# Two attention and two feed-forward layers on 8 cores: from whole layers with split products to batch-by-batch layers with float32 attention

## What was changed

The kernel is written anew around batches. Every layer is done for batch 0 and then for batch 1, and one program for each engine lays parts of one batch's next layer between parts of the other batch's present one. In both attentions scores, values and projections, as well as the keys, values and queries of attention 1, the mixture's logits and the key and value products of attention 0, are single float32 products; the queries of attention 0 and the feed-forward keep three fp32r passes, now on 256 columns. A head's 77 keys stay whole: a step of attention 0 is four heads of one batch, with even and odd heads in the upper and lower 64 rows of the array, and a step of attention 1 is eight heads of 128 tokens, on groups of 32 rows, with values in groups of 32 output columns. The host packs and transposes the inputs, context included, so that each load is one plain copy; `W_q` comes in pieces of 256 KB and 768 KB. `stay_warm` is gone but for 18 products at the start. The core of the diff:

```diff
...
-            def scores(t, b):
-                n = B * t + b
-                pe.wait_ge(q_ready, t + 1)
-                if t == 0:
-                    pe.wait_ge(keys_ready, b + 1)
-                    pe.wait_ge(c_ready, 1)
-                at_least(pe, ex_ready, n - 1)
-                for q in range(NC):
-                    out = s_bank[n % 2][:, q * PAIR:(q + 1) * PAIR]
-                    if q == 0:
-                        nc.tensor.matmul(out, ident16[:, :], causal16[:, :], start=True, stop=False)
-                    at = (b * NC + q) * P
-                    last = nc.tensor.matmul(out, qT[t % 2][:, at:at + P], keys[b][:, :, :], start=q > 0, stop=True)
-                last.then_inc(s_psum, 1)
-            def weigh_values(t):
-                h, k = divmod(t, GROUP)
-                pe.wait_ge(pt_lo, tail_unit(h) + 1)
-                if t == 0:
-                    pe.wait_ge(vals_ready, 4 * B)
-                if out_bank(t) is o_bank:
-                    at_least(pe, ot_lo, t)
-                else:
-                    pe.wait_ge(q_ready, HP)
-                    pe.wait_ge(ex_ready, B * HP)
-                for b in range(B):
-                    out, cols = out_bank(t)[:, b * N:(b + 1) * N], slice(b * N, (b + 1) * N)
-                    for n, (a, c) in enumerate(PASSES):
-                        nc.tensor.matmul(out, vmain[b][a][:, :], pT[t % PTS][c][:, cols], start=n == 0, stop=False)
-                    for n, (a, c) in enumerate(PASSES):
-                        last = nc.tensor.matmul(out, vtail[b][a][0:TAILS, k, :], tailT[h][c][0:TAILS, cols],
-                                                start=False, stop=n == 2)
-                last.then_inc(pv_done, 1)
-            def project(t, batches):
-                pe.wait_ge(ot_lo, t + 1)
-                pe.wait_ge(wo_ready, t * PIECES // HP + 1)
-                for b in batches:
-                    if t == 0:
-                        nc.tensor.matmul(p_bank[b][:, :], zero16[:, 0:P], zero16[:, :], start=True, stop=False)
-                    for q in range(NC):
-                        at = (b * NC + q) * P
-                        for n, (a, c) in enumerate(PASSES):
-                            last = nc.tensor.matmul(p_bank[b][:, q * D:(q + 1) * D], oT[t % OTS][a][:, at:at + P], wo[c][:, t, :],
-                                                    start=False, stop=t == HP - 1 and q == NC - 1 and n == 2)
-                if t < GROUP or t == HP - 1:
-                    last.then_inc(proj_done, 1)
...
+class Attention0:
+    GROUPS = H // 4
+    STEPS = B * GROUPS
+    RING = 3
...
+    def queries(self, pe, s):
+        b, g = divmod(s, self.GROUPS)
+        at_least(pe, self.q_ready, s)
+        pe.wait_ge(self.wq_ready, g + 1)
+        for k in range(DC):
+            if g == 0:
+                pe.wait_ge(self.xt_lo, DC * b + k + 1)
+        for i in range(2):
+            at = (2 * g + i) * P
+            for n, (k, (a, e)) in enumerate((k, ab) for k in range(DC) for ab in PASSES):
+                last = self.nc.tensor.matmul(self.q_bank[:, i * N:(i + 1) * N], self.wq[a][:, k, at:at + P], self.xT[b][e][:, k, :],
+                                             start=n == 0, stop=n == 2 * DC + 1)
+        last.then_inc(self.q_psum, 1)
+    def scores(self, pe, s):
+        b = s // self.GROUPS
+        pe.wait_ge(self.q_ready, s + 1)
+        if s == 0:
+            pe.wait_ge(self.st.prologue.key_done, 1)
+            pe.wait_ge(self.st.prologue.val_done, 1)
+            pe.wait_ge(self.mask_ready, 2)
+        for h in range(2):
+            at_least(pe, self.ex_ready, 2 * (s - 1) + h + 1)
+            self.nc.tensor.matmul(self.s_bank[h][:, 0:2 * SK], self.ident16[:, :], self.causal16[:, :], start=True, stop=True)
+        for n, (q, i) in enumerate((q, i) for q in range(NC) for i in range(2)):
+            for h in range(2):
+                rows = slice(h * DK0, (h + 1) * DK0)
+                last = self.nc.tensor.matmul(self.s_bank[h][:, n * SK:(n + 1) * SK], self.qT[s % 2][rows, i, q * P:(q + 1) * P],
+                                             self.st.key0[rows, b * SK:(b + 1) * SK], start=False, stop=True, skip_group_check=True)
+                if n == 3:
+                    last.then_inc(self.s_psum, 1)
+    def transpose_p(self, pe, s):
+        for h in range(2):
+            pe.wait_ge(self.p_ready, 2 * s + h + 1)
+            at_least(pe, (self.pt_even, self.pt_odd)[h], s)
+            if s == 0:
+                pe.wait_ge(self.xt_lo, DC * B)
+            for i in range(2):
+                for q in range(NC):
+                    last = self.nc.tensor.transpose(self.t_bank[h][0:SK, i * N + q * P:i * N + (q + 1) * P], self.prob[s % 2][:, h, 2 * q + i, :],
+                                                    self.st.early["ident"])
+            last.then_inc(self.t_psum, 1)
+    def weigh_values(self, pe, s):
+        b = s // self.GROUPS
+        at_least(pe, self.ot_ready, s)
+        pe.wait_ge(self.pt_even, s + 1)
+        pe.wait_ge(self.pt_odd, s + 1)
+        for h in range(2):
+            last = self.nc.tensor.matmul(self.o_bank[h * DK0:(h + 1) * DK0, :], self.st.val0[0:SK, b * DK0:(b + 1) * DK0], self.pT[s % 2][0:SK, h, :],
+                                         start=True, stop=True)
+        last.then_inc(self.pv_done, 1)
+    def project(self, pe, s):
+        b, g = divmod(s, self.GROUPS)
+        pe.wait_ge(self.ot_ready, s + 1)
+        if s == 0:
+            pe.wait_ge(self.st.wo_in, 16)
+        if s == self.GROUPS:
+            pe.wait_ge(self.st.slots.done, 1)
+        for i in range(2):
+            for q in range(NC):
+                last = self.nc.tensor.matmul(self.p_bank[b][:, q * D:(q + 1) * D], self.oT[s % 2][:, i, q * P:(q + 1) * P], self.wo[:, 2 * g + i, :],
+                                             start=g == 0 and i == 0 and q == 0, stop=g == self.GROUPS - 1 and i == 1, skip_group_check=True)
+        last.then_inc(self.proj_done, 1)
...
+    def weigh(self, pool, s, h):
+        pool.wait_ge(self.inv_ready, 2 * s + h + 1)
+        at_least(pool, self.t_psum, 2 * (s - 2) + h + 1)
+        self.nc.gpsimd.tensor_tensor(self.prob[s % 2][:, h, :, :], self.ex[s % self.RING][:, h, :, :],
+                                     self.rinv[s % self.RING][:, h, :].unsqueeze(2).to_broadcast([P, 4, SK]), ALU.mult).then_inc(self.p_ready, 1)
...
+    def up(self, pe, u):
+        b, p = divmod(u, FC // 2)
+        if p == 0:
+            pe.wait_ge(self.xt_lo, b + 1)
+        if u == 0:
+            pe.wait_ge(self.w1_ready, DC)
+            pe.wait_ge(self.st.att0.q_ready, Attention0.STEPS)
+        if u == 1:
+            pe.wait_ge(self.st.att0.ex_ready, 2 * Attention0.STEPS)
+        at_least(pe, self.h_lo, u - 2)
+        for j in range(2):
+            t = 2 * p + j
+            for n, (k, (a, e)) in enumerate((k, ab) for k in range(DC) for ab in PASSES):
+                last = self.nc.tensor.matmul(self.h_bank[u % 3][:, j * N:(j + 1) * N], self.w1[a][:, k, t * P:(t + 1) * P], self.xT[b][e][:, k, :],
+                                             start=n == 0, stop=n == 2 * DC + 1)
+        last.then_inc(self.h_psum, 1)
...
-                    pe.wait_ge(q_lo, DC * b + c + 1)
-                at_least(pe, ex_ready, n - BANKS + 1)
-                out = s_bank[n % BANKS][:, 0:2 * PAIR]
-                at = (b * NC + q) * P
-                nc.tensor.matmul(out, st.pos[:, q * P:(q + 1) * P], st.bias_rows[:, 4 * g:4 * g + 4, :], start=True, stop=False)
-                for k, (a, e) in enumerate(PASSES):
-                    last = nc.tensor.matmul(out, qT[a][:, c, at:at + P], st.keys[b][e][:, 4 * g:4 * g + 4, :], start=False, stop=k == 2)
-                last.then_inc(s_psum, 1)
...
+    def scores(self, pe, m):
+        b, q, g = m // 4, m // 2 % 2, m % 2
+        if m % 4 == 0:
+            pe.wait_ge(self.q_ready, b + 1)
+        if m == 0:
+            pe.wait_ge(self.st.prologue.keys1_ready, B)
+            pe.wait_ge(self.st.prologue.bias_ready, 2)
+        at_least(pe, self.ex_ready, 2 * self.step_before(m) + 2)
+        tok = slice(q * P, (q + 1) * P)
+        for j in range(2):
+            at = 32 * (2 * g + j)
+            self.nc.tensor.matmul(self.banks_of(m)[j][:, 0:4 * SK], self.st.pos[at:at + 4, tok], self.st.bias_rows[at:at + 4, :, :], start=True, stop=True)
+        for c in range(DC):
+            for j in range(2):
+                at = 32 * (2 * g + j)
+                last = self.nc.tensor.matmul(self.banks_of(m)[j][:, c * 2 * SK:(c + 1) * 2 * SK], self.qT[b][at:at + 32, c, tok],
+                                             self.st.keys1[b][at:at + 32, c, :, :], start=False, stop=True, skip_group_check=True)
+                if c == DC - 1:
+                    last.then_inc(self.s_psum, 1)
+    def weigh_values(self, pe, b, q):
+        m = 4 * b + 2 * q
+        pe.wait_ge(self.pt_even, m + 2)
+        pe.wait_ge(self.pt_odd, m + 2)
+        if m == 0:
```

(214 more changed lines are left out.)

2416 lines of the change are left out of this document (956 added, 1460 removed).

## The program it belongs to

```python
# x: (16, 256, 256); ctx: (16, 77, 256); everything float32
x = x + attention0(layernorm(x), ctx)   # 16 query heads of 64, one shared key and value head, causal mask over 77 keys
x = x + gelu(layernorm(x) @ w1 + b1) @ w2 + b2        # 256 -> 1024 -> 256
x = x + attention1(layernorm(x), ctx)   # 16 heads of 16, logits + (i - j) * w_rel[head]
# soft mixture of 16 experts with 16 slots each
xn = layernorm(x) * gamma + beta
logits = unit(xn) * scale @ unit(mu)    # 256 tokens x 256 slots
slots = softmax_over_tokens(logits).T @ xn
slots = gelu(slots @ w1[e] + b1[e]) @ w2[e] + b2[e]
x = x + softmax_over_slots(logits) @ slots
```

## The kernel as it stood

| what | value |
|---|---|
| time, median of 3 (range) | 170.68 us (170.66 to 170.9) |
| span of the profiled execution, slowest core | 169.4 us |
| PE busy | 150.8 us (89%), 1110 matmuls |
| DVE busy | 113.6 us (67%) |
| ACT busy | 95.0 us (56%) |
| POOL busy | 82.7 us (49%) |
| granted TensorE clock, 0 to 15 us, 15 to 30 us, after | 0.93, 0.85, 1.00 |
| first query product of attention 0, by the chain | 16.0 us |
| last projection of attention 0 ends | 69.9 us |
| first full product of the feed-forward | 79.9 us |
| last residual sum of the feed-forward begins | 101.1 us |
| scores of attention 1 on the chain | 111.4 us |
| last residual sum of attention 1 | 141.1 us |

### Profiler output for the unedited kernel

One profiled execution on the slowest core, in us unless ns is written; L12 is line 12 of the kernel. 1 busy time (PEld: TensorE's weight loads), 2 busy tenths in 40 slices (PEclk: granted clock), 3 DMA queues, 4 the chain that ended last, 5 costly groups with the idle time before them and its releaser, 6 DMA issues.

```text
span 169.4 us, 3228 instructions; the slowest of 8 cores (166.4 to 169.4 us)
## 1 busy us (share of the span) xinstructions
PE 150.8 (89%) x1110; PEld 132.2 (78%) x1110; DVE 113.6 (67%) x272; ACT 95.0 (56%) x279; POOL 82.7 (49%) x140
## 2 busy tenths in 40 slices
PE   0959999989999999997999998979998999799973
PEld 0948777667789999996898998869986988687652
DVE  0287077889887549777645428787998499666652
ACT  3205278999994469222856440298999223475610
POOL 1040148899654692034499962739797425200000
PEclk9995699999999999999999999999999999999999
DMA  4896005000096000001360001982300000000003
GB/s 115 198 299 175 8 14 137 2 2 2 0 318 212 0 4 0 0 7 40 67 196 11 4 2 33 201 251 70 71 0 0 4 0 0 0 6 2 0 4 124
DMA packets 13845, 10.92 MB, mean 65 GB/s; under 512 B 6675, under 2 KB 12893, under 8 KB 13829
## 3 DMA queue, kind: packets, MB, share of 16 engines
q1 hardware_dynamic: 13285, 10.59, 22.7%
q10 hardware_dynamic: 544, 0.13, 0.3%
HBM read 9.42 MB, written 0.52 MB: 59 GB/s over the span
## 4 chain that ended last, share of the span: by engine, by line
PE 47%; DVE 19%; ACT 13%; POOL 7%; DMA 6%; issue 5%; SPq 1%; DVEq 0%; ACTq 0%; POOLq 0%
PE ffn_h_bank L1762 7%; DMA all_raw<-in_L_xattn_W_q 6%; PE ffn_o_bank L1777 6%; ACT att_ex L1468 6%; PE att_p_bank L505 4%; ACT att_ex L577 3%; DVE ffn_w_w_lo L642 3%; POOL att_prob L770 3%; PE att_s_bank L451 2%; PE att_o_bank L489 2%; PE att_o_bank L1416 2%; DVE all_stats L237 2%; PE att_q_bank L434 2%; PE att_o_bank L491 2%; DVE all_xn L258 2%
## 5 line engine op out<-in xcount | busy, mean ns | idle before, releaser
L770 POOL TENSOR_TENSOR att_prob<-att_ex,att_rinv 128x256 f32<-128x256 f32 x16 | 11.4, 714 | 11.1 <-DVE att_rinv L667 11.1
L246 POOL TENSOR_SCALAR all_var_eps<-all_mean_var 128x2 f32<-128x2 f32 x8 | 3.0, 369 | 27.3 <-DVE all_mean_var L241 27.3
L577 ACT ACTIVATE att_ex<-att_s_bank,att_mx 128x77 f32<-128x77 f32 x64 | 14.7, 351 | 1.3 <-DVE att_mx L656 1.3
L1616 POOL TENSOR_TENSOR att_prob<-att_ex,att_rinv 128x256 f32<-128x256 f32 x16 | 9.9, 618 | 6.9 <-DVE att_rinv L1542 6.9
L237 DVE BATCH_NORM_STATS2 all_stats<-all_x 128x6 f32<-128x256 f32 x16 | 6.0, 418 | 8.4 <-DMA all_x<-in_x 8.2
L451 PE MATMUL att_s_bank<-att_keys,att_qT 128*128 128x154 f32 x64 | 11.5, 305 | 0.0
L1880 DVE TENSOR_TENSOR ffn_hT_lo<-ffn_h_bank,ffn_hT_hi 128x512 fp32r<-128x512 f32 x8 | 5.3, 688 | 7.2 <-ACT ffn_hT_hi L1823 7.2
L661 DVE TENSOR_REDUCE att_rsum<-att_ex 128x4 f32<-128x308 f32 x16 | 7.6, 474 | 3.4 <-ACT att_ex L577 3.4
L505 PE MATMUL att_p_bank<-att_wo_hi,att_oT_hi 128*128 128x256 f32 x32 | 9.4, 294 | 0.2 <-DVE att_oT_lo L683 0.2
L656 DVE TENSOR_REDUCE att_mx<-att_s_bank 128x4 f32<-128x308 f32 x16 | 6.9, 466 | 3.9 <-PE att_s_bank L451 3.9
L505 PE MATMUL att_p_bank<-att_wo_lo,att_oT_hi 128*128 128x256 f32 x32 | 9.0, 282 | 0.0
(11 more groups left out here) (408 smaller groups left out, 577.3 us busy)
## 6 DMA issues: line engine op xcount, KB each, us to landing
all_raw<-in_L_ffn_w SPq DMA_DIRECT2D x3, 1024.0 KB, 8.4
all_raw<-in_L_xattn_W_q SPq DMA_DIRECT2D x1, 1024.0 KB, 10.7
all_raw<-in_L_xattn_W_o SPq DMA_DIRECT2D x1, 1024.0 KB, 12.9
all_raw<-in_L_ffn_w SPq DMA_DIRECT2D x2, 512.0 KB
all_x<-in_x SPq DMA_DIRECT2D x2, 256.0 KB, 6.7
all_xn<-in_L_xattn_w_kv SPq DMA_DIRECT2D x1, 512.0 KB, 3.8
out<-moe_y SPq DMA_DIRECT2D x4, 128.0 KB, 1.8
all_val_tail<-all_val SPq DMA_DIRECT2D x8, 52.0 KB
```

Of the source, the lines that this page charges most:

```text
L577: last = nc.scalar.activation(ex[n % RING][:, r, :], s_bank[n % 2][:, r * SK:(r + 1) * SK], ACT.Exp, bias=mx[n % 2][:, r:r + 1])
L770: nc.gpsimd.tensor_tensor(main, e[:, :, :, 0:MAIN], w.to_broadcast([P, NC, 2, MAIN]), ALU.mult).then_inc(p_ready, 1)
L1616: nc.gpsimd.tensor_tensor(main, e[:, :, 0:MAIN].rearrange("p (i h) k -> p i h k", i=2), w.to_broadcast([P, 4, MAIN]).rearrange("p (i h) k ...
```

## On the chip

The edit cost 21.8% of the run time.

The changed kernel is slower: 212.02 us median of five runs (207.81 to 216.91) against 170.9 us. The ratio is 1.2185, 95% interval 1.2059 to 1.231.

The account below looks back on a forecast made before the run. TensorE (89% busy) was taken to bound the stages, a serial chain of small steps the seams. Start -5, seams -7 and -7, mixtures -4 and attention 0 -2 gave -25 us: 146 us, range 136 to 158.

Parts of the forecast that it names:

- Attention 1 loses the three passes.: Attention 1: the three split passes go and values run on four tiles; no separate gain was given in the sum.
- the -7 us of the seam: Feed-forward's sum (101.1) to scores (111.4): 10 us, to shrink by 7 as batch 0 passes under batch 1's matmuls.
- Attention 0 remains about 52 us.: Attention 0: its 54 us become about 52 us, about 6.5 us a step, counted as -2 us.
- The start, -5 us.: First query product: a 256 KB weight piece behind a small packed load lets it start near 10.5 us, -5 us.
- The seams, -7, -7 and -4 us.: Attention 0 to feed-forward -7 us, feed-forward to attention 1's scores -7, one mixture passing under attention 1 -4 net.
- The tiles overlap or not.: Both attentions: without row and column tile overlap, 7 us return for attention 0's values, 4 for its scores, 8 for attention 1.
- the rival to the forecast: Whole kernel: tiles do not overlap, and exposed second mixture with lowered clock returns 9 us: about 174 us; slower at 0.09.
- The rival's other way of slower: Second mixture: exposed, with a TensorE clock lowered by its gaps, it returns another 9 us; slower overall at 0.09.

## Afterwards

### Why the prediction was wrong

**The main cause is attention 1.** The changed kernel took 212.02 us where 146 us were forecast, and 1.2185 times the kernel before. Between the profiles of the two slowest cores, the stretch from the last sum of the feed-forward to the last sum of attention 1 grew from 38.0 to 64.6 us, which is 26.6 of 36.6 us. It is no longer bound by an engine but by one chain of small steps. In the first kernel the transposes came three steps behind the scores, with four score banks and six exponential buffers; TensorE waited some 3 us in all. The new schedule has one pair of score banks from step 4 on, issues the transposes of a step right behind the scores of the next, and has VectorE look for the next maxima before the present sums. TensorE then waits five times for the probabilities, 13.5 us in all, and the granted clock is at 0.50 to 0.52 in the windows 118 to 132, 139 to 159 and 166 to 176 us, so the products between the waits take twice as long: eight transposes took 1.93 us there and 0.87 us at the upper level in attention 0.

Further runs show what this is worth in attention 1. With the first mixture moved out of the stretch it took 62.7 us, and the kernel 207.62 us, not clearly less than the changed kernel. With two steps in flight as well (both bank pairs for all steps, transposes two scores later, sums ahead of the next maxima, which no run separates) it took 49.3 us, and the kernel 197.01 us, by the ratios 11.6 us less than the changed one. With 80 transposes without use in the waits that were left, its clock was 0.93, it took 45.8 us, and the kernel 193.11 us. Together that is 16.7 us of the 37 us back. With VectorE's sums moved ahead and nothing else, the stretch was 3.4 us shorter and the time of the kernel the same (ratio 1.2171 against 1.2185). So the order of the queues is the larger part and the clock, which follows the waits, the smaller: transposes without use in the changed kernel, where they put the clock at 0.94 to 0.96, gave 4.4 us, and together with the sums moved ahead 11.5 us. In the kernel before, without its 93 transposes without use, the clock fell to 0.75 in the 12 us around the seam behind the feed-forward and was at 0.99 from 112 to 141 us, and that cost 3.2 us in all. The 7.8 us of the 26.6 that remain are idle time of TensorE (10.9 us in place of 3.0), with the longest wait, 4.7 us, before the values; no run takes them out.

The Trainium skill describes how the clock gets there (TensorE: Matmul & The Clock Gate, "HAM oscillation — how this bites in real kernels"): where TensorE's bursts of work are short against its waits, the clock gate throttles again in a wait, and the next burst starts at the low rate. The waits of that page are for transfers, those of this case for other engines. The traces agree: 0.50 in the 20 us window of the changed kernel with waits of up to 2.8 us around it, 0.51 in a 17 us window of the kernel with two steps in flight, where TensorE still waits once for 3.7 us, and 0.93 with idle transposes in the waits. The same page says ("Part 4: PE-mode transpose") that the full rate does not engage for transposes in TensorE's transpose mode. Here transposes by the identity did hold the clock up in three kernels (0.93 to 0.97), so for these the measurement decides.

**"Attention 1 loses the three passes."** The forecast said this of TensorE's work, gave the steps of attention 1 no term in its sum, only -7 us to the seam before them, and never asked how many steps the new queue order keeps in flight. The passes went, but TensorE's work was not what the time hung on: with the clock at 0.93 and two steps in flight it was busy 34.95 us in attention 1, against 35.02 us from 103.1 to 141.1 us before, transposes without use included in both. This is the step that failed: with the -7 us of the seam, which lies in this stretch, 31 us were forecast for it, and 64.6 us were measured.

**"Attention 0 remains about 52 us."** A step as such is what was forecast, 6.4 us at full clock: scores 1.05 and mask 0.13, queries 1.63, transposes 0.87, projection 1.73, values 1.01. But from the first query to the last sum it took 76.4 us against 58.3 on the two slowest cores. The trace accounts for the 18 us like this, and no run took these terms apart: 4.8 us of keys, values and mixture norms of layer 1 that used to lie in the feed-forward (1.25, 1.88, 0.98, 0.70), some 4.5 us of the feed-forward's first three units put ahead of the last projection, some 14 us at half clock in four stretches in place of 3.6 us before, half of which is loss, and 7.0 us in which TensorE has nothing under way, in place of 2.3. Taking 10 us of TensorE's work out, by a projection in one fp32r pass, left the kernel at 209.23 us (ratio 1.2191 against 1.2185). So the float32 projection is not the cause of the slowdown, and its price was sized well: 1.73 us for four of them, the 0.43 us each that was forecast. The float32 scores and values of attention 0 were not run in passes.

**The start, -5 us.** It gave 2.8 on the slowest cores: the first query product came at 13.2 in place of 16.0 us (11.1 to 14.1 in place of 14.6 to 16.0 over the eight cores). The small weight piece, with all packed loads in flight at once, had landed by 10.2 us and was split after VectorE had taken the statistics of batch 1, whose x landed at 10.8 us. A start near 10.5 us left no time for rounding and splitting: from the landing of the weight to the product it was 3.0 us here and 2.7 us before.

**The seams, -7, -7 and -4 us.** They did close: scores of attention 1 begin at 110.8 us, before the feed-forward's last sum at 115.9. But the stretch of the feed-forward shrank by 2.5 us and that behind attention 1 by 2.8 us only. The end is set by the chain of one mixture: 25.5 us with one mixture left, 25.8 us with both side by side. A second batch beside the first was nearly free there, so there was little to hide. The forecast took the idle time in a seam for gain; the work moved into it lengthened the stage where it now stands, and the stage lost its second batch as filler.

**The tiles overlap or not.** That they do not was part of the rival to the forecast, which came to 174 us, and it held in part. The 64-row scores do not overlap: 16 instructions of 77 columns in 1.05 us are 66 ns each, and the 154-column ones before took 0.57 us for four, 143 ns each: half the columns, half the time, nothing side by side. The 64-column values do (four of 512 columns in 1.01 us, an estimate of 1.7 us one after another from the 0.43 us of two with 256 columns), and so do the 32-column ones of attention 1 (32 of 128 columns in 1.01 us, 3.4 us by the same estimate). The rival's other way of slower, a clock lowered by gaps, was right, but it was priced at 9 us together with the second mixture and placed in the mixture, while most of it sat in attention 1. That the rival had the direction is not that it had the mechanism: it too left out the waits of the queues.

**What stays open.** On the core read, the best of these kernels is 16.3 us longer than the kernel before: 12.7 us more in attention 0, of which the parts named above are read from the trace and not run one by one, 7.8 us more in attention 1, and 4.2 us less in the other two. By the times it is 20.7 us, as its slowest cores are longer than the one read.

### What to carry to other kernels

Before a kernel is laid out batch by batch, count for each stage how many steps the in-order queues keep between the scores of a step and its transposes; splitting the batches halves the work that can fill each link of the chain, and a seam closed on paper can be paid for by every step if only one is in flight. A busy share that falls on all engines at once while the time rises is this case, and here taking work away from one of them did not help (10 us less work on TensorE in attention 0: no change). Read the granted clock by stretch, but treat it as a follower: first more steps in flight, then transposes without use in the waits that are left.

### What was not expected of the hardware

On the core shown, the clock fell to 0.50 from 54 to 56 us while TensorE was busy without a gap, after eight products of one column (L251) and scores and queries as in the steps before it:

```profile
51.28 1.05 PE L251 MATMUL all_pair<-all_ones,all_mu 128*128 128x1 f32 x8
```

These products do not explain it: all eight cores ran them between 47.4 and 52.3 us, and on cores 1, 2, 5 and 7 the clock stayed at 1.00 from 28 to 70 us. What lowered it on the others is open. The same program thus ran with different clocks on different cores of one run, and the stretch behind attention 1 took 25.5 us at a clock of 0.87 on one core and 27.7 us at 0.75 on another.

Less work came with a lower clock: with the one-pass projection the granted clock from 30 to 77.7 us was 0.86 to 0.92 over the eight cores, in place of 0.93 to 0.99. And row halves of 64 did not run side by side with 77 columns, where the Trainium skill (TensorEngine Tiling (Array Packing), "Theoretical Speedup") puts up to a factor of two; the 66 ns each of this trace decide.
